# A latents stage in another order, and expert products that wait for less

## The diff under test

In the latents stage the two layer norms in a row become one pass of statistics (the variance of the second follows from the first), the low parts of the weights move from GpSimd to VectorE, loads are ordered by first use with a semaphore each, the store of the normalised latents is issued as 16 transfers in place of 64, and the next chunk is turned between the queries and the keys of the chunk before. The last context row's work moves into the middle. The zero fill moves to SyncE in the Mamba stage. In the experts the up products wait for W1's low parts alone, and the down products for W2's.

```diff
 # latents, sync
-                for g in range(4 * c, 4 * c + 4):
-                    for b in range(BPG):
-                        sp.dma_start(xe[4 * g + b, 0:L, :], ln[L * b:L * b + L, g, :]).then_inc(stored, 16)
+                rows = xe[16 * c:16 * c + 16, 0:L, :].rearrange("(g b) l d -> b l g d", b=BPG)
+                for b in range(BPG):
+                    sp.dma_start(rows[b], ln[L * b:L * b + L, 4 * c:4 * c + 4, :]).then_inc(stored, 16)
 # latents, vector
-                dve.tensor_scalar(ve[:, 4 * c:4 * c + 4], mv[:, 4 * c:4 * c + 4, 1], EPS, None, ALU.add).then_inc(var, 1)
+                dve.tensor_scalar(ve[:, 4 * c:4 * c + 4], mv[:, 4 * c:4 * c + 4, 1], 1.0 + EPS, EPS * EPS,
+                                  ALU.mult, ALU.add).then_inc(var, 1)
...
+            statistics(0)
+            dve.wait_ge(g_in, 16)
+            normalise(0)
+            weights_low(0, wq, wqh, wql)
+            low(0)
+            weights_low(1, wk, wkh, wkl)
+            statistics(1)
+            normalise(1)
+            last_row()
+            low(1)
+            statistics(2)
+            normalise(2)
+            last_normed()
+            statistics(3)
+            normalise(3)
+            low(2)
+            low(3)
+            last_rotated()
 # latents, tensor
+            turn(0)
+            for c in range(C):
+                project(c, 0, wqh, wql)
+                if c + 1 < C:
+                    turn(c + 1)
+                if c == 2:
+                    last_turn()
+                if c == 3:
+                    last_project()
+                project(c, 1, wkh, wkl)
 # latents, scalar
-            if kv["zeros"]:
-                act.wait_ge(x_in[C - 1], 16)
-                act.wait_ge(zero_set, 1)
-                for dram in kv["zeros"][:2]:
-                    act.dma_start(dram.rearrange("(p j) d -> p j d", p=P),
-                                  kv["zeros"][2][:, :].unsqueeze(1).to_broadcast([P, SLOTS // P, D])).then_inc(kv["zeros"][3], 16)
 # mamba, sync, behind the loads
+            if zeros:
+                sy.wait_ge(s["zero_set"], 1)
+                for dram in zeros[:2]:
+                    sy.dma_start(dram.rearrange("(p j) d -> p j d", p=P),
+                                 zeros[2][:, :].unsqueeze(1).to_broadcast([P, SLOTS // P, D])).then_inc(zeros[3], 16)
 # mamba, gpsimd
+            if zeros:
+                pool.memset(zeros[2][:, :], 0.0).then_inc(s["zero_set"], 1)
 # experts, tensor
             def unit(u, p):
-                pe.wait_ge(s["w_lo"], 4 * u + 4)
+                pe.wait_ge(s["w_lo"], 4 * u + 2)
                 pe.wait_ge(s["xl"], u + 1)
                 pe.wait_ge(s["unit_hid"], u + 1)
...
                 turn(u + 1)
                 pe.wait_ge(s["yrow"], u + 1)
+                pe.wait_ge(s["w_lo"], 4 * u + 4)
                 for f in range(FT):
```

More of the change, by code:

```diff
@@ L43, in latents_phase @@
     C = 4
-    WIN = 5
     with ExitStack() as ctx:
@@ L54, in latents_phase @@
         last = sb("last", [B, D])
-        n1 = sb("n1", [P, GRP, D])
+        cen = [sb(f"cen{i}", [P, 4, D]) for i in range(2)]
         ln = sb("ln", [P, GRP, D])
@@ L60, in latents_phase @@
         rs = sb("rs", [P, GRP])
-        half = sb("half", [P, GRP])
+        half = sb("half", [P, 4])
         st2 = sb("st2", [B, 6])
@@ L64, in latents_phase @@
         ve2 = sb("ve2", [B, 2])
+        xc = sb("xc", [B, D])
         xl = sb("xl", [B, D])
@@ L73, in latents_phase @@
         psL = ctx.enter_context(nc.psum_tensor("l_psL", [P, 2, 512], F32))
-        x_in, w_in, gb_in, zero_set = [sem(f"l_x_in{c}") for c in range(C)], sem("l_w_in"), sem("l_gb_in"), sem("l_zero_set")
+        x_in, w_in, g_in, i_in = [sem(f"l_x_in{c}") for c in range(C)], [sem(f"l_w_in{i}") for i in range(2)], sem("l_g_in"), sem("l_i_in")
         half_set, stats, aggr, var, rstd = (sem("l_" + n) for n in ("half_set", "stats", "aggr", "var", "rstd"))
-        norm, scaled, ln_ready = sem("l_norm"), sem("l_scaled"), sem("l_ln_ready")
+        centred, ln_ready = sem("l_centred"), sem("l_ln_ready")
         w_hi, w_lo, lnT_lo = sem("l_w_hi"), sem("l_w_lo"), sem("l_lnT_lo")
-        a_in = sem("l_a_in")
+        last_in, a_in = sem("l_last_in"), sem("l_a_in")
         turned, turned_out, proj, proj_out = (sem("l_" + n) for n in ("turned", "turned_out", "proj", "proj_out"))
         stored = sem("l_stored")
-        last_ready, last_var, last_rstd, last_t, last_tout, last_k, last_mul, last_keys = (
-            sem("l_last" + n) for n in "abcdefgh")
+        last_stats, last_aggr, last_var, last_rstd, last_centred, last_ready, last_t, last_tout, last_k, last_mul, last_keys = (
+            sem("l_last_" + n) for n in ("stats", "aggr", "var", "rstd", "centred", "ready", "turned", "t_out", "k", "mul", "keys"))
         block = ctx.enter_context(nc.Block())
@@ L87, in _, with load_x @@
         def _(sp):
-            for c in range(C):
+            def load_x(c):
                 sp.dma_start(X[:, 4 * c:4 * c + 4, :], io["x"][:, 4 * c:4 * c + 4, :]).then_inc(x_in[c], 16)
-            sp.wait_ge(w_in, 16 * WIN)
+            load_x(0)
+            sp.dma_start(wq[:, :, :], io["wq"]).then_inc(w_in[0], 16)
+            load_x(1)
+            load_x(2)
+            load_x(3)
             for n in ("cos", "wv", "sin", "wo"):
@@ L94, in _ @@
                 sp.wait_ge(ln_ready, c + 1)
-                for g in range(4 * c, 4 * c + 4):
-                    for b in range(BPG):
-                        sp.dma_start(xe[4 * g + b, 0:L, :], ln[L * b:L * b + L, g, :]).then_inc(stored, 16)
-            sp.wait_ge(last_ready, 4)
+                rows = xe[16 * c:16 * c + 16, 0:L, :].rearrange("(g b) l d -> b l g d", b=BPG)
+                for b in range(BPG):
+                    sp.dma_start(rows[b], ln[L * b:L * b + L, 4 * c:4 * c + 4, :]).then_inc(stored, 16)
+            sp.wait_ge(last_ready, 1)
             sp.dma_start(xe[:, L, :], xl[:, :]).then_inc(stored, 16)
-            sp.wait_ge(stored, 16 * (B + 1))
+            sp.wait_ge(stored, 16 * (BPG * C + 1))
             sp.wait_ge(a_in, 16 * 4)
@@ L107, in _ @@
             pool.wait_ge(half_set, 1)
[L109 to L122, removed]
+            for c in range(C):
+                pool.wait_ge(var, c + 1)
+                pool.tensor_tensor(rs[:, 4 * c:4 * c + 4], ve[:, 4 * c:4 * c + 4], half[:, :], ALU.pow).then_inc(rstd, 1)
+                if c == 1:
+                    pool.wait_ge(last_var, 1)
+                    pool.tensor_tensor(ve2[:, 1:2], ve2[:, 0:1], half[0:B, 0:1], ALU.pow).then_inc(last_rstd, 1)
@@ L124, in _, with statistics @@
         @block.vector
         def _(dve):
-            if kv["zeros"]:
-                dve.memset(kv["zeros"][2][:, :], 0.0).then_inc(zero_set, 1)
-            dve.wait_ge(gb_in, 16)
-            def statistics(i, c, src):
+            def statistics(c):
+                dve.wait_ge(x_in[c], 16)
                 for g in range(4 * c, 4 * c + 4):
-                    dve.bn_stats(st[:, g, :], src[:, g, :]).then_inc(stats, 1)
-                dve.wait_ge(stats, 4 * (i + 1))
+                    dve.bn_stats(st[:, g, :], X[:, g, :]).then_inc(stats, 1)
+                dve.wait_ge(stats, 4 * (c + 1))
@@ L134, in statistics @@
                 for g in range(4 * c, 4 * c + 4):
                     dve.bn_aggr(mv[:, g, :], st[:, g, :]).then_inc(aggr, 1)
-                dve.wait_ge(aggr, 4 * (i + 1))
-                dve.tensor_scalar(ve[:, 4 * c:4 * c + 4], mv[:, 4 * c:4 * c + 4, 1], EPS, None, ALU.add).then_inc(var, 1)
+                dve.wait_ge(aggr, 4 * (c + 1))
+                dve.tensor_scalar(ve[:, 4 * c:4 * c + 4], mv[:, 4 * c:4 * c + 4, 1], 1.0 + EPS, EPS * EPS,
+                                  ALU.mult, ALU.add).then_inc(var, 1)
@@ new lines, in normalise @@
+            def normalise(c):
+                for i in range(4):
+                    g = 4 * c + i
+                    dve.scalar_tensor_tensor(cen[c % 2][:, i, :], X[:, g, :], mv[:, g, 0:1], gb[:, 2, :],
+                                             ALU.subtract, ALU.mult).then_inc(centred, 1)
+                dve.wait_ge(rstd, c + 1)
+                for i in range(4):
+                    g = 4 * c + i
+                    dve.wait_ge(centred, g + 1)
+                    t = dve.scalar_tensor_tensor(ln[:, g, :], cen[c % 2][:, i, :], rs[:, g:g + 1], gb[:, 3, :],
+                                                 ALU.mult, ALU.add)
+                t.then_inc(ln_ready, 1)
@@ L139, in low, with weights_low @@
+            def weights_low(i, w, hi, lo):
+                dve.wait_ge(w_hi, i + 1)
+                dve.tensor_tensor(lo[:, :, :], w[:, :, :], hi[:, :, :].bitcast(F32), ALU.subtract).then_inc(w_lo, 1)
             def low(c):
@@ L144, in low @@
                                   ALU.subtract).then_inc(lnT_lo, 1)
[L146 to L189, removed]
+            def last_row():
+                dve.wait_ge(last_in, 32)
```

(122 more changed lines are left out.)

## The computation

```
# 1: cross attention; its latents are x, already normalised once
ln  = layer_norm(_layernorm(x), gamma_l, beta_l)
xn  = layer_norm(ctx, gamma_x, beta_x)
q   = ln @ Wq;  k = [rope(xn @ Wk), ln @ Wk];  v = [xn @ Wv, ln @ Wv]
x   = x + softmax(q k^T / 8) v @ Wo
# 2: x = x + mamba2(_layernorm(x))
# 3: self attention, then 8 experts, 2 for each token
for e in range(8):
    mid = gelu(flat @ exp_W1[e] + exp_b1[e])
    out = out + w_full[:, e:e+1] * (mid @ exp_W2[e] + exp_b2[e])
```

## Where the time went without the edit

| what | value |
|---|---|
| median of three runs | 1775.39 us (1774.23 to 1779.03) |
| the profiled execution's own time | 1781.06 us, span 1779.0 us |
| TensorE busy | 1458.6 us (82%) |
| VectorE busy | 1344.9 us (76%) |
| ScalarE busy | 938.2 us (53%) |
| GpSimd busy | 618.4 us (35%) |
| latents stage (first 95 us): TensorE busy | 53.39 us |
| experts (1440 to 1745 us): TensorE busy | 250.95 of 305 us, clock 0.96 |

### One profiled run, no edit

The page is one execution under the profiler, slowest core; times in us unless marked ns, Lnnn a source line. Parts: engine busy times, 40 slices in busy tenths (PEclk is TensorE's granted clock), DMA queues, the critical chain, the costliest instruction groups (busy, mean ns, idle before and its releaser), DMA issues. The chain is left out here.

```text
span 1779.0 us, 32151 instructions
## 1 busy us (share of the span) xinstructions
PE 1458.6 (82%) x9678; PEld 1294.8 (73%) x9679; DVE 1344.9 (76%) x3323; ACT 938.2 (53%) x2424; POOL 618.4 (35%) x576
## 2 busy tenths in 40 slices
PE   2869999999999999959898985897984078888870
PEld 1657888888888888848787874887883078888870
DVE  5469999999999999838888884777775157777753
ACT  1336666666566656525656673333230078878750
POOL 2134444444444444413343433444442600000006
PEclk9989999999999999976787886777675589999995
DMA  9410100100101001020000000000001522122214
GB/s 324 138 40 28 34 27 27 33 27 27 33 27 30 30 27 33 9 83 1 1 0 0 0 1 1 1 1 0 0 1 45 204 102 88 36 83 83 88 32 140
DMA packets 51828, 83.75 MB, mean 47 GB/s; under 512 B 7040, under 2 KB 36544, under 8 KB 49600
## 3 DMA queue, kind: packets, MB, share of 16 engines
q1 hardware_dynamic: 31760, 42.12, 7.6%
q0 software_dynamic: 5376, 25.17, 4.0%
q10 hardware_dynamic: 14640, 15.82, 2.6%
HBM read 55.76 MB, written 27.33 MB: 47 GB/s over the span
## 5 line engine op out<-in xcount | busy, mean ns | idle before, releaser
L370 POOL TENSOR_TENSOR a_K<-a_r 128x512 f32<-128x512 f32 x128 | 174.7, 1365 | 239.6 <-DVE a_r L446 239.6
L27 PE MATMUL a_psK<-a_xh,wkh 128*128 128x256 f32 x512 | 159.2, 311 | 1.4 <-DVE a_xl L427 1.4
L29 PE MATMUL a_psK<-a_xh,wkl 128*128 128x256 f32 x512 | 146.1, 285 | 0.0
L28 PE MATMUL a_psK<-a_xl,wkh 128*128 128x256 f32 x512 | 145.8, 285 | 0.0
L633 PE MATMUL a_psS<-a_K,a_Q 128*128 128x289 f32 x512 | 138.1, 411 | 1.9 <-POOL a_K L370 1.9
L27 PE MATMUL e_ps<-e_xh,e_w1h 128*128 128x256 f32 x336 | 99.3, 296 | 39.5 <-DVE e_w2l L1911 37.0
L922 DVE SCALAR_TENSOR_TENSOR m_acc<-m_pad,m_cols,m_acc 128x128 f32<-128x128 f32 x288 | 111.3, 458 | 18.6 <-ACT m_pad L1077 18.4
L412 DVE SCALAR_TENSOR_TENSOR a_cen<-a_C,a_mv,gb 128x256 f32<-128x256 f32 x128 | 119.4, 973 | 0.0
L27 PEld LDWEIGHTS a_psK<-a_xh,wkh 128*128 128x128 f32 x512 | 98.9, 193 | 22.6 <-issue 14.6
L633 PEld LDWEIGHTS a_psS<-a_K,a_Q 128*128 128x128 f32 x512 | 91.9, 190 | 26.5 <-POOL a_K L370 3.7
L1868 ACT ACTIVATE e_mid<-e_ps,e_be 128x256 f32<-128x256 f32 x168 | 79.4, 474 | 56.7 <-PE e_ps L29 45.8
(11 more groups left out here) (308 smaller groups left out, 4852.7 us busy)
## 6 DMA issues: line engine op xcount, KB each, us to landing
a_C<-in_ctx SPq DMA_DIRECT2D x64, 256.0 KB, 2.6
e_w<-in_e_w POOLq DMA_DIRECT2D x16, 1024.0 KB, 7.8
token_rows<-zero ACTq DMA_DIRECT2D x1, 6400.0 KB, 25.4
expert_rows<-zero ACTq DMA_DIRECT2D x1, 6400.0 KB, 45.4
e_xs<-token_rows SPq DMA_DIRECT2D x22, 256.0 KB, 2.7
expert_rows<-e_yr SPq DMA_DIRECT2D x22, 256.0 KB, 2.2
a_xt<-tail_values SPq DMA_DIRECT2D x64, 33.0 KB
X<-in_x SPq DMA_DIRECT2D x4, 512.0 KB, 7.8
```

The lines of the kernel that those rows point to most:

```text
L27: eng.matmul(out, a[0], b[0], start=start, stop=False)
L28: eng.matmul(out, a[0], b[1], start=False, stop=False)
L29: return eng.matmul(out, a[1], b[0], start=False, stop=stop)
L370: pool.tensor_tensor(K[j % 2][:, 2 * G:2 * G + 2, 0:256], r1[G][:, :, :], r2[G][:, :, :], ALU.add).then_inc(s["keys"], 1)
```

## Timing with the edit

The kernel now needs 3.3% less time.

The changed kernel takes 1719.1 us (median of four runs, 1711.82 to 1723.31); the kernel before took 1777.21 us beside it (four runs, 1774.23 to 1779.94). The ratio is 0.9669, 95% interval 0.9631 to 0.9707: faster by 3.3%. The profiled run is the fastest of the four, 1711.82 us, while the profiled execution of the kernel before (1781.06 us) was slower than its four timed runs; so the two traces lie 69 us apart where the medians lie 58 us apart.

A forecast was written before the change was run, and what follows sets the result against it. Bounds: the latents stage, serial on one chunk at a time, and the experts, where TensorE is nearly always at work. Latents 29 us plus experts 24 us make 53 us: 1775.4 - 53 = 1722 us, range 1705 to 1738.

The forecast's parts named there:

- two mechanisms: Latents stage: fill off ScalarE and chunks overlapped, 29 us; experts: up products no longer wait for the second matrix's split, 24 us.
- The experts: Experts stage: of TensorE's 37.0 us wait for the second matrix's split, about 1.2 us a unit is won, 24 us.
- the high end of the range: Experts stage: ScalarE takes back most of the gain, so the kernel takes 1738 us.
- The fill on ScalarE: Latents stage: moving the zero fill off ScalarE's queue, idle for 18.41 us, brings the first product some 18 us earlier.
- The overlap of chunks: Latents stage: serial turn and split hidden, chunks 12 to 13 us apart, about 3 us on each of three boundaries, 9 us.
- The last row's keys ahead of the last product: End of the latents stage: the last row's keys, which ended it at 99.9 us, move earlier, another 3 us.
- The latents stage in all: Latents stage: earlier first product, chunk overlap and moved keys, less some overlap or slow clock at the start, give 29 us.
- The other side: Mamba stage: 12.8 MB fill delays its start 25 to 45 us, experts gain nothing; about 1785 us; chance of slower 0.02.

## Looking back

### Why the prediction was right

It named 1722 us, by 53 us of gain; 1719.1 us and 58 us were measured. Its two mechanisms are the cause: the latents stage became 31.2 us shorter and the experts 33.9 us, by the traces. Each was shown alone: with the experts' wait changed alone the kernel took 1748.26 us beside 1781.13 (32.9 us less), with the latents stage and the fill's place changed and the experts' wait as before 1751.81 us (29.3 us less). Some terms were mis-sized, and their errors partly cancelled.

- **The experts, said to give 24 us: too low.** The stage went from 298.3 to 264.4 us, 33.9 us, and 34.3 us with that wait changed alone. The step that was mis-sized: ScalarE loads its Gelu table ahead of a unit's first Gelu, so ScalarE was to become the pace and only 1.2 us a unit could be won. At the boundary that was read, the earliest first Gelu that the load allows (1573.1) lies 1.2 us ahead of the old one (1574.32); there ScalarE had waited 1.25 us for the first up tile, and that wait went, as said. But the Gelu phase got shorter too, from the first Gelu to the next weight split 5.75 us before (1560.33 to 1566.08) and 5.46 after (1511.05 to 1516.51); the unit went from 13.99 to 12.37 us. Ten of the 21 units have no such load, and in them ScalarE had waited 2.3 to 2.7 us for the first up tile. And three units of the kernel before took 15.4 us from first Gelu to first Gelu, with a granted clock of 0.89 where their neighbours at 14.0 us had 1.00; in each the slow products began 1.5 us behind the end of a TensorE wait of about 1.85 us, and after the change, with that wait gone, the clock is 1.00 in every unit but the first (0.93). In all, ScalarE's waits for up tiles fell from 45.8 to 0.6 us. ScalarE did not become the pace: TensorE is busy 260.8 of the 264.4 us and waited 2.7 us for ScalarE in all, most of it at two boundaries where ScalarE loads two tables in a row. So the high end of the range, ScalarE taking back most of the gain, did not happen.
- **The fill on ScalarE, said to cost 18 us: too much by itself.** With the fill moved alone the stage became 11.2 us shorter, since the layer norm was ready only at 20.75 us and the turn at 22.8 us. Beside the new order it is worth 18.2 us: put back into the changed kernel it moved the start of cross attention from 71.9 to 90.1 us. With the whole change the first product comes at 15.91 us in place of 36.44, so the 18 us that were forecast for it became 20.5, but by the earlier layer norm as well as by the fill.
- **The overlap of chunks, said to bring them to 12 to 13 us: right.** They are 12.1 us apart, by the splits at 24.82, 36.90 and 48.97 us.
- **The last row's keys ahead of the last product, said to give 3 us: somewhat less.** They had ended the stage 3.8 us behind the ordinary keys and now end 4.7 us ahead of them, but their products hold up the last chunk's keys by about 1.8 us (ScalarE waits 2.59 us there and 0.80 us elsewhere), which leaves about 2 us.
- **The latents stage in all, said to give 29 us: 31.2 us.**
- **The other side, a Mamba stage held up by the fill, did not come.** The Mamba stage took 311.8 us with the fill and 321.2 us before. The large weights' split there began 7.8 us into the stage before and 8.3 us after (782.87 - 775.06 and 757.54 - 749.28). The fill was issued behind the loads, from 761.62 us on, and its second table landed 39.6 us after its issue, where it took 45.4 us in its old place. A second fill added to the kernel before, in the Mamba stage, left its time where it was (ratio 1.0004). The Trainium skill, DMA: Bandwidth & Descriptors, section "Issuing engines are not separate DMA queues", says that another issuing engine only saves the time that the issue takes on the sequencer, "which is usually small relative to the DMA itself". The runs agree with the first half: the transfers took about as long in either place, and what was won (11.2 to 18.2 us) is at most about the time that the issue had held ScalarE. The second half does not hold here: the issue of the second table took 19.62 us of 45.4 on ScalarE and 14.71 us of 39.6 on SyncE.

In the traces the two stages won 65.1 us, 12 more than the sum of 53; the medians show 58. So 53 lies nearer to 58 than the working deserves, and that is luck: the two traced executions lie 69 us apart, and the 11 us between that and the medians are differences between runs that no step of the prediction reckoned with. The traces show some in stages that no line of the change was to speed up: in the Mamba loop, of which the last section tells, and at the end of cross attention. Its last stretch in the kernel before and in the changed one (columns: stretch, length, busy times of TensorE, its weight loads, VectorE, ScalarE, GpSimd, granted clock, DMA share, GB/s):

```profile
760.00:774.50 14.50, 10.03 (x72) 7.13 (x71) 1.44 (x4) 4.72 (x15) 0.30 (x2) 1.00 0.00 1
```

```profile
729.00:748.70 19.70, 15.24 (x72) 10.71 (x70) 1.44 (x4) 4.56 (x15) 0.29 (x2) 0.65 0.00 1
```

The same 72 products take 10.03 us with the clock at 2.4 GHz throughout and 15.24 us where it fell to 1.2 GHz in the middle, behind a wait of 1.45 us for VectorE that both traces have. That is 5.2 of the 5.4 us of that stage. Cross attention took 671.8 us in the run with the fill alone moved and 677.5 us in the one with the experts' wait alone changed, so it goes both ways in kernels that don't touch it; it is not a cost of the change.

### What to carry to other kernels

A wait that covers two operands is worth splitting when the first consumer reads only one of them: here a wait for half the count made the stage 34.3 us shorter, of 37.0 us that TensorE had waited. When the released engine feeds another, ask in that engine's waits how much of its time was starving (here 45.8 us), and ask it of all units and not of one boundary: the table load that was to hold ScalarE stands in 11 of 21. And a large transfer can hold its issuing engine (here for 19.62 us), so it belongs on an engine that nobody waits for; what that wins is set by whatever is ready next, so look for the second hold-up behind the first.

### What the hardware showed that was not expected

**The Mamba loop has two rhythms.** In eight profiles the stage took 311.5 to 313.8 us three times and 318.5 to 321.2 us five times. In the loop's middle a unit took about 17.05 us in the first kind and mostly about 18.0 us in the second. A stretch of 200 us in each, from the kernel before and the changed one:

```profile
815.00:1015.00 200.00, 180.12 (x992) 163.07 (x992) 169.32 (x460) 126.93 (x281) 77.26 (x66) 0.76 0.00 0
```

```profile
789.00:989.00 200.00, 182.68 (x1053) 168.20 (x1052) 178.83 (x481) 129.47 (x285) 90.38 (x69) 0.81 0.06 21
```

The granted clock differs, 0.76 and 0.81, and with it the work done in the same time (992 and 1053 products). The kernel with the fill in attention has runs at 1716.94, 1716.45, 1706.11 and 1706.72 us, two values 10 us apart, so a kernel's own runs may differ in this. One execution can pass from one to the other: with the fill alone moved, two units of 18.43 and 17.96 us were followed by units of 17.02 to 17.12 us to the loop's end. Which comes first, the clock or the rhythm, is not shown. The Trainium skill, TensorE: Matmul & The Clock Gate, "Part 1: The HAM clock gate", says that the clock's window runs free of the kernel's start, so that where the clock changes varies between runs. By that the rhythm could be a matter of chance; no run here shows it. Against it stands that the three short profiles, and no others, have both the fill and its memset in this stage; no run here decides between the two.

**VectorE slowed beside GpSimd.** Four normalising operations took 5.70 us (in the run with the fill alone moved) and 5.77 us (in the kernel before) while GpSimd split the weights, and 1.67 or 1.68 us in the later chunks. In the new order, where GpSimd splits nothing, they take 1.66 us in the first chunk too, and VectorE splits the weights itself, in 1.22 us a matrix where GpSimd took 2.34 and 2.51.
